# Expert weights loaded once an expert and copied per tile, output stores awaited by VectorE, first-norm loads on a queue of their own

**Profile.** How to read it: one execution, slowest core, us unless ns; L and a number is a source line. 1 busy time by engine, 2 the same in 40 slices (tenths; PEclk the granted TensorE clock), 3 DMA queues, 4 the chain that set the end, 5 groups by cost and what they waited for, 6 DMA issues and landing times. The chain is left out here.

```text
span 6723.0 us, 109009 instructions
## 1 busy us (share of the span) xinstructions
PE 4425.0 (66%) x22321; PEld 2740.4 (41%) x22368; DVE 4409.4 (66%) x9246; ACT 2123.9 (32%) x3871; POOL 3340.0 (50%) x3127
## 2 busy tenths in 40 slices
PE   6999988875333333366666665566666663999873
PEld 3455543332000000144444444444444342777751
DVE  8999988888999999766666665444444355111126
ACT  0000024445999999411211112100000000333222
POOL 1000027664555555477777774477777745111135
PEclk9999999998666666588888887777777766999985
DMA  0000026665000100155666656344444543888852
GB/s 6 17 9 10 9 52 148 145 147 128 30 27 27 31 27 27 41 99 97 97 96 96 96 96 93 126 155 148 152 153 151 210 112 122 272 274 271 264 169 80
DMA packets 367985, 724.35 MB, mean 108 GB/s; under 512 B 77240, under 2 KB 222142, under 8 KB 359712
## 3 DMA queue, kind: packets, MB, share of 16 engines
q0 software_dynamic: 144624, 351.35, 25.8%
q1 hardware_dynamic: 216080, 340.13, 15.4%
q10 hardware_dynamic: 7200, 32.03, 1.2%
HBM read 504.82 MB, written 187.10 MB: 103 GB/s over the span
## 5 line engine op out<-in xcount | busy, mean ns | idle before, releaser
L112 POOL DMA_INDIRECT slots_by_target<-pay,target_slot x831 | 948.4, 1141 | 669.3 <-PE OE L966 431.2
L1043 POOL DMA_INDIRECT rowsS<-hyperedge_rows,idxS x928 | 1013.2, 1092 | 340.4 <-issue 281.0
L1500 POOL DMA_INDIRECT rows<-h_table,idxT x880 | 914.3, 1039 | 394.8 <-issue 249.9
L1520 PE MATMUL pm<-rows,ohT 128*128 128x257 f32 x1760 | 679.9, 543 | 434.7 <-DVE big L1581 410.3
L966 PE MATMUL OE<-Pb,xs 128*32 128x512 f32 (+1 forms) x2352 | 410.9, 863 | 738.5 <-DVE xs L830 738.5
L1581 DVE TENSOR_TENSOR big<-big,pm 128x257 f32 x880 | 372.2, 423 | 713.7 <-issue 458.5
L1520 PEld LDWEIGHTS pm<-rows,ohT 128*128 128x128 f32 x1760 | 427.5, 266 | 664.1 <-issue 593.9
L1096 PE MATMUL pmS<-rowsS,ohS 128*128 128x256 f32 x1856 | 633.5, 501 | 86.8 <-DVE rowsS L1217 78.6
L448 PE MATMUL placed_sums<-onehot_tile,onehot_row 128*128 128x464 f16 x3328 | 670.8, 360 | 0.3 <-DVE onehot_tile L515 0.3
L656 PE MATMUL running<-onehot_edge,onehot_node 128*128 128x512 bf16 (+1 forms) x2738 | 542.1, 352 | 131.5 <-SPq L588 109.9
L811 DVE SCALAR_TENSOR_TENSOR Pb<-negative_b,ai,low 128x1251 f32<-128x1251 f32 x392 | 584.6, 1510 | 14.3 <-ACT low L897 14.3
(11 more groups left out here) (337 smaller groups left out, 7244.3 us busy)
## 6 DMA issues: line engine op xcount, KB each, us to landing
w<-in_L_gnn_w_dram SPq DMA_DIRECT2D x322, 512.0 KB
expert_inputs<-zeroE SPq DMA_DIRECT2D x64, 1024.0 KB
log_counts<-snap POOLq DMA_DIRECT2D x49, 625.5 KB, 5.2
negative_log_counts<-log_counts ACTq DMA_DIRECT2D x49, 625.5 KB, 3.3
negative_log_counts<-no_edge POOLq DMA_DIRECT2D x49, 625.5 KB
log_counts_in<-negative_log_counts SPq DMA_DIRECT2D x49, 625.5 KB, 3.8
xt<-expert_inputs SPq DMA_DIRECT2D x161, 128.0 KB, 2.8
expert_outputs<-ye POOLq DMA_DIRECT2D x161, 128.0 KB, 3.8
```

The lines of the kernel that those rows point to most:

```text
L112: self.pool.indirect_dma_start(self.table[:, :], bass.IndirectOffsetOnAxis(ap=self.slot[:, c:c + 1], axis=0), self.pay[:, c, :], None, bou ...
L1043: pool.indirect_dma_start(rows[:, n % B, q, :], None, k.OEB[:, :], bass.IndirectOffsetOnAxis(ap=idx[:, n * Q + q:n * Q + q + 1], axis=0), ...
L1500: pool.indirect_dma_start(rows[:, n % B, q, 0:FEAT], None, k.H[:, :], bass.IndirectOffsetOnAxis(ap=idx[:, n * Q + q:n * Q + q + 1], axis=0 ...
L1520: pe.matmul(pm[:, q, 0:FEAT + 1], oh[:, u, q, :], rows[:, u, q, :], start=True, stop=True).then_inc(s_mm, 1)
```

**Starting point.**

| | us |
|---|---|
| median of 3 runs | 6747.68 |
| the runs | 6726.24, 6747.68, 6759.04 |
| profiled execution | 6724.62 |
| its span (first to last instruction) | 6723.0 |
| TensorE busy | 4425.0 (66%) |
| VectorE busy | 4409.4 (66%) |
| ScalarE busy | 2123.9 (32%) |
| POOL busy | 3340.0 (50%) |

**Computes.**

```python
x = _layernorm(x + _L0_gnn_ref(x, edge_index, ...), axis=-1)          # the first norm
h = feats * rsqrt(deg_out)[:, None]
m = segment_sum(h[src], dst) * rsqrt(deg_in)[:, None]
x = m @ W_gc + b_gc + (feats @ W_res + b_res)
vals, idx = top_k(x @ Wg + bg, 2); gates = softmax(vals)
h  = rows of x sorted by expert                                        # at most 1024 an expert
h1 = gelu(einsum('ecd,edh->ech', h, w1) + b1[:, None, :], approximate=False)
h2 = einsum('ech,ehd->ecd', h1, w2) + b2[:, None, :]
core = sum over the two choices of gate * h2
y = x + core, normed over the rows, then layer norm
```

**Patch.** In the first norm xc has four buffers. SyncE issues only loads: the first four at once, then each as its buffer is used. The stores of H move to POOL, behind its clearing of big2, with the waits for their landing.

In routing, SyncE also loads b1 and b2, stores the parts of b2, and reads the finished table into a row that stays (`etabr`); TensorE turns b1 behind its last product; VectorE saves the running tile count of the experts (`eends`), splits b2 between the table and the gates, and copies the turned b1 at its end.

In the experts, SyncE loads the weights of each expert once, into one of four resident buffers (`w1r`, `w2r`, `b2r`). For expert e it first waits until the last tile of expert e - 4 has been copied (`eends` holds the tile count up to it), then issues three loads, then waits until expert e - 1 has landed and counts `s_ready` up. For each tile VectorE copies w1 and b2, and ScalarE copies w2, from the resident buffer into working buffers (two each for w1 and w2). POOL loads xt: it waits until tile t is turned, loads t + 4, then stores t, without a wait for a landing. VectorE waits by itself until store t - 2 has landed. Each of the four reads the table for itself.

```diff
-        xc = sb("xc", [P, 2, K, FEAT], F32)
+        XB = 4
+        xc = sb("xc", [P, XB, K, FEAT], F32)
...
         @block.sync
         def _(sp):
             def load(r):
-                u = r % 2
-                if r >= 2:
-                    sp.wait_ge(s_used, r - 1)
+                u = r % XB
+                if r >= XB:
+                    sp.wait_ge(s_used, r - XB + 1)
...
-            def store(r):
-                sp.wait_ge(s_h, (r + 1) * K)
-                sp.dma_start(rows(k.H, r, K), hs[:, r % 2, :, :]).then_inc(s_st[r % 2], 16)
             load(0)
...
             load(1)
...
-            for r in range(NR):
-                if r + 2 < NR:
-                    load(r + 2)
-                store(r)
-            sp.wait_ge(s_st[0], 16 * ((NR + 1) // 2))
-            sp.wait_ge(s_st[1], 16 * (NR // 2))
+            for r in range(2, NR):
+                load(r)
         @block.gpsimd
         def _(pool):
             pool.wait_ge(s_e, 32)
...
             pool.memset(k.big2[:, :, :], 0.0).then_inc(s_gi, 1)
+            for r in range(NR):
+                pool.wait_ge(s_h, (r + 1) * K)
+                pool.dma_start(rows(k.H, r, K), hs[:, r % 2, :, :]).then_inc(s_st[r % 2], 16)
+            pool.wait_ge(s_st[0], 16 * ((NR + 1) // 2))
+            pool.wait_ge(s_st[1], 16 * (NR // 2))
...
-                dve.wait_ge(s_x[r % 2], 16 * (r // 2 + 1) + (16 if r == NR - 1 else 0))
-                o(dve.tensor_tensor(y, y, xc[:, r % 2, :, :], ALU.add))
+                dve.wait_ge(s_x[r % XB], 16 * (r // XB + 1) + (16 if r == NR - 1 else 0))
+                o(dve.tensor_tensor(y, y, xc[:, r % XB, :, :], ALU.add))
...
+            sp.dma_start(b1r[:, :], k.b1[:, :]).then_inc(s_b, 16)
+            sp.dma_start(b2r[:, :], k.b2[:, :]).then_inc(s_b, 16)
             for r in range(2, NR):
                 load(r)
             sp.wait_ge(s_tab, 1)
...
+            sp.wait_ge(s_b2, 1)
+            sp.dma_start(k.b2parts[:, :, :], b2p[:, :, :]).then_inc(s_out, 16)
             sp.wait_ge(s_out, stored)
+            sp.dma_start(k.etabr[:, :], k.etab[:, :]).then_inc(s_row, 16)
+            sp.wait_ge(s_row, 16)
...
+            pe.wait_ge(s_b, 32)
+            pe.wait_ge(s_x3T, NTILE)
+            for c in range(HID // P):
+                last = pe.transpose(p3[:, 0, c * E:(c + 1) * E], b1r[:, c * P:(c + 1) * P], k.ident[0:E, 0:E])
+            last.then_inc(s_bt, 1)
...
+            o(dve.tensor_copy(k.eends[:, :], e3[:, 1, :]))
+            dve.wait_ge(s_b, 32)
+            o(dve.tensor_copy(b2p[:, 0, :], b2r[:, :]))
+            o(dve.tensor_tensor(b2r[:, :], b2r[:, :], b2p[:, 0, :], ALU.subtract))
+            o(dve.tensor_copy(b2p[:, 1, :], b2r[:, :]))
+            o(dve.tensor_tensor(b2r[:, :], b2r[:, :], b2p[:, 1, :], ALU.subtract))
+            o(dve.tensor_copy(b2p[:, 2, :], b2r[:, :]))
+            dve.sem_inc(s_b2, 1)
...
+            dve.wait_ge(s_bt, 1)
+            o(dve.tensor_copy(k.b1T[:, :, :].rearrange("p c e -> p (c e)"), p3[:, 0, 0:HID // P * E]))
...
-        B = 4
-        tab = sb("etab", [1, 4 * P], I32)
...
-        b1T = sb("b1T", [P, HK, EXPERTS], F32)
-        w1 = sb("w1", [P, B, 2, HID], F32)
-        w2 = sb("w2", [P, B, HK, FEAT], F32)
+        B, NB = 4, 4
+        tab, b1T = k.etabr, k.b1T
+        w1r = sb("w1_resident", [P, NB, 2, HID], F32)
+        w2r = sb("w2_resident", [P, NB, HK, FEAT], F32)
+        b2r = sb("b2_resident", [3, NB, FEAT], BF16)
+        w1 = sb("w1", [P, 2, 2, HID], F32)
+        w2 = sb("w2", [P, 2, HK, FEAT], F32)
...
-        b2r = sb("b2r", [EXPERTS, FEAT], F32)
-        b2p = sb("b2_parts", [EXPERTS, 3, FEAT], BF16)
...
-            sp.dma_start(tab[:, :], k.etab[:, :]).then_inc(s_in, 16)
-            sp.dma_start(b1r[:, :], k.b1[:, :]).then_inc(s_in, 16)
-            sp.dma_start(b2r[:, :], k.b2[:, :]).then_inc(s_in, 16)
-            sp.wait_ge(s_in, loaded)
-            sp.wait_ge(s_b2, 1)
-            sp.dma_start(k.b2parts[:, :, :], b2p[:, :, :]).then_inc(s_b2s, 16)
-            sp.wait_ge(s_b2s, 16)
-            def load(t, u, i):
-                e = sp.value_load(tab[0:1, bass.ds(t, 1)], min_val=0, max_val=EXPERTS - 1)
-                at = sp.value_load(tab[0:1, bass.ds(t + 2 * P, 1)], min_val=0, max_val=SLOTS // P)
-                sp.wait_ge(s_y, t + 1)
-                sp.sem_inc(idle["sp"], 1)
-                sp.dma_start(xt[:, u, :], k.xbuf[bass.ds(at * P, P), :]).then_inc(s_lx[u], 16)
-                sp.dma_start(w1[:, u, :, :], k.w1[bass.ds(e, 1), :, :].rearrange("a (c p) n -> p (a c) n", p=P)).then_inc(s_ld[u], 16)
-                sp.dma_start(w2[:, u, :, :], k.w2[bass.ds(e, 1), :, :].rearrange("a (c p) n -> p (a c) n", p=P)).then_inc(s_ld[u], 16)
-                sp.dma_start(b2[:, u, :], k.b2parts[bass.ds(e, 1), :, :].rearrange("a j n -> (a j) n")).then_inc(s_ld[u], 16)
-            tiles(sp, load)
+            for e in range(EXPERTS):
+                u = e % NB
+                if e >= NB:
+                    end = sp.value_load(k.eends[0:1, e - NB:e - NB + 1], min_val=0, max_val=MT)
+                    sp.wait_ge(s_c1, end * 2 + 1)
+                    sp.sem_inc(idle["sp"], 1)
+                    sp.wait_ge(s_c2, end + 1)
+                    sp.sem_inc(idle["sp"], 1)
+                sp.dma_start(w1r[:, u, :, :], k.w1[e, :, :].rearrange("(c p) n -> p c n", p=P)).then_inc(s_ld[u], 16)
+                sp.dma_start(w2r[:, u, :, :], k.w2[e, :, :].rearrange("(c p) n -> p c n", p=P)).then_inc(s_ld[u], 16)
+                sp.dma_start(b2r[:, u, :], k.b2parts[e, :, :]).then_inc(s_ld[u], 16)
+                if e:
+                    sp.wait_ge(s_ld[(e - 1) % NB], 48 * ((e - 1) // NB + 1))
+                    sp.sem_inc(s_ready, 1)
+            sp.wait_ge(s_ld[(EXPERTS - 1) % NB], 48 * ((EXPERTS - 1) // NB + 1))
+            sp.sem_inc(s_ready, 1)
...
-            def hidden(t, w, loaded):
+            def hidden(t, w):
...
-                pe.wait_ge(s_ld[w], loaded)
+                pe.wait_ge(s_c1, t * 2 + 3)
...
                 pe.wait_ge(s_yc, t + 1)
+                pe.wait_ge(s_c2, t + 2)
                 pe.wait_ge(s_g, t + 3)
...
+            act.sem_inc(s_c2, 1)
             def body(t, u, i):
                 e = act.value_load(tab[0:1, bass.ds(t, 1)], min_val=0, max_val=EXPERTS - 1)
+                act.wait_ge(s_ready, e + 1)
+                act.wait_ge(s_y, t + B - 1)
+                act.sem_inc(idle["act"], 1)
+                act.activation(w2[:, u % 2, :, :], w2r[:, bass.ds(e % NB, 1), :, :].rearrange("p a c n -> p (a c) n"),
+                               ACT.Copy).then_inc(s_c2, 1)
                 act.wait_ge(s_h, t + 3)
-                act.wait_ge(s_y, t + B - 1)
...
                 for c in range(HK):
...
-            tiles(act, body)
+            with act.Fori(0, MT // B) as i:
+                for u in range(B):
+                    body(i * B + u, u, i)
+            body(MT - 1, 0, MT // B)
...
+            dve.sem_inc(s_c1, 1)
+            def weights(t, u):
+                e = dve.value_load(tab[0:1, bass.ds(t, 1)], min_val=0, max_val=EXPERTS - 1)
+                dve.wait_ge(s_ready, e + 1)
+                dve.wait_ge(s_h, t + 1)
+                dve.sem_inc(idle["dve"], 1)
+                dve.tensor_copy(w1[:, u % 2, :, :], w1r[:, bass.ds(e % NB, 1), :, :].rearrange("p a c n -> p (a c) n")).then_inc(s_c1, 1)
+                dve.tensor_copy(b2[:, u % B, :], b2r[:, bass.ds(e % NB, 1), :].rearrange("p a n -> p (a n)")).then_inc(s_c1, 1)
...
-            def outputs(t, u):
+            def outputs(t, u, stored):
                 dve.wait_ge(s_y, t + B + 1)
-                dve.wait_ge(s_yfree, t + 1)
+                if stored is not None:
+                    dve.wait_ge(s_st[u % 2], stored)
+                    dve.sem_inc(idle["dve"], 1)
...
-            rows(0, 0)
-            rows(1, 1)
-            with dve.Fori(0, MT // B - 1) as i:
+            for t in range(2):
+                rows(t, t)
+                weights(t, t)
+            for t in range(B):
+                rows(t + 2, t)
+                weights(t + 2, t + 2)
+                outputs(t, t, 16 * (t // 2) if t >= 2 else None)
+            with dve.Fori(1, MT // B - 1) as i:
                 for u in range(B):
...
-                    outputs(i * B + u, u)
+                    weights(i * B + u + 2, u + 2)
+                    outputs(i * B + u, u, i * (8 * B) + 16 * (u // 2))
             for t in range(MT // B * B - B, MT):
...
-                outputs(t, t)
+                    weights(t + 2, t + 2)
+                outputs(t, t, 16 * (t // 2))
         @block.gpsimd
         def _(pool):
-            pool.sem_inc(s_yfree, 2)
-            def store(t, u, stored):
+            def load(t, u):
+                at = pool.value_load(tab[0:1, bass.ds(t + 2 * P, 1)], min_val=0, max_val=SLOTS // P)
+                pool.dma_start(xt[:, u, :], k.xbuf[bass.ds(at * P, P), :]).then_inc(s_lx[u], 16)
+            def store(t, u):
```

(70 more changed lines are left out.)

16 lines of the change are left out of this document (removed).

**Estimate beforehand.** The prediction took POOL's serial stores to bound the experts and xc waits the first norm. Savings of 105.1 + 7 + 3.3 + 27.5 = 142.9 us gave 6581.7, then 6593 us with half the gap to the median; range 6555 to 6665.

**After the run.** Change in run time: -2.4%.

| | before | after | forecast |
|---|---|---|---|
| median, us | 6751.88 (4 runs) | 6583.91 (4 runs) | 6593 |
| lowest to highest | 6726.24 to 6759.04 | 6576.75 to 6590.24 | 6555 to 6665 |
| profiled execution | 6724.62 | 6590.24 | 6581.7 |

The ratio is 0.9758 with a 95% interval of 0.9729 to 0.9787: faster, by 168 us in the medians and 134.4 in the profiled executions, and inside the range. The first view is the one of the earlier trace rows, in the kernel after, with the same columns: the experts from the turn of tile 3 to the last output, the quiet stretch, and the first norm.

What follows compares the result with a forecast made beforehand.

Steps and rivals of the forecast that it cites:

- The total: Whole kernel: 142.9 us saved off the profiled execution, giving 6581.7, and a median of 6593 us.
- The chain of stores: Experts: POOL's one store at a time sets the 4.88 us step; without that wait and with less traffic, TensorE's 4.14.
- The steps: Experts: 159.5 steps of 4.22 us, allowing for low clock and late landings; 105.1 us saved.
- Rival (a): Experts: POOL held or xt late, steps of 4.5 us, 98 us saved in all, 6626 to 6650; chance 0.20.
- The added work: Experts, per tile: VectorE 2.7 us, ScalarE 2.6 (3.9 in the fourth), costed at nothing under TensorE's 4.14.
- The held issue: Experts: VectorE's w1 copy may delay a POOL issue by up to 1.1 us; 3.4 us still under 4.14.
- Start and first norm: Experts' start: early preparation saves 7 us (5 to 9); first norm: xc waits go, 27.5 us saved, 28.3 at most.
- The end: End of the experts: last store issued 3.7 us earlier, about 1 us after TensorE's end; 3.3 us saved.
- Rival (b): Experts: the wait only moves, steps stay 4.88 us, 37.8 us saved, 6687 to 6710; chance 0.08.
- Rival (c): Experts: ScalarE reloads its table at each Copy/Gelu switch, 5.6 us a tile, 77 slower, 6802 to 6825; chance 0.07.

Runs made afterwards that it cites:

- e1: Kernel before with VectorE instead of POOL waiting for store landings, weights still loaded for every tile; 6619.47 us, ratio 0.9796.
- e6: Kernel before, serial stores kept, only the first halves of w1 and w2 loaded for each tile, the others zeros; 6610.08 us, ratio 0.9816.
- e8: Kernel after with a Gelu ahead of ScalarE's loop and xt loaded from ScalarE's queue, POOL only storing; 6571.72 us, ratio 0.9759.
- e5: Kernel after with one Gelu of a single column ahead of ScalarE's loop; 6582.49 us, ratio 0.9773.
- e10: Kernel after with one more VectorE copy within SBUF, 128x2048 f32, in each tile; 6597.05 us in one execution.
- e9: Kernel after with ScalarE's copy of w2 done as Exp, needing another table than Gelu; 6698.25 us in one execution.
- e3: Kernel before with the new first norm alone; 6702.24 us, ratio 0.9937.
- e7: Kernel before with VectorE waiting for the stores and the new first norm, weights still loaded for each tile; 6593.92 us, ratio 0.9791.
- e2: Kernel after with POOL waiting for each store's landing again and signalling VectorE; 6745.25 us, ratio 0.999.
- e4: Kernel after with the first norm's part undone, so routing and experts alone; 6610.28 us, ratio 0.9786.

**Why the prediction was right, point by point.**

**The total.** The stages gave 147.9 us for 142.9, and that closeness is partly luck: the steps gave 8.3 more than forecast and the first norm 2.0, and the end 4.8 less. The execution profiled came 8.5 us over the forecast one (6590.24 for 6581.7), since the 13.2 of scatter outweigh those 5.0, and the median 9 under 6593.

**The chain of stores.** Right, and shown: e1 removes it alone and reaches steps of 4.22. The forecast gave its credit to the whole change, and held that traffic falling by half would bring landings to their shortest. They fell from 3.8 to 2.5 us, but e1 shows that this was not needed, and e6 that it would have been enough by itself. What the forecast did not say is that the two halves of the change are redundant in the steps.

**The steps.** Forecast 4.22 us, measured 4.17: 113.4 saved for 105.1. The allowance for late landings was a little large, and the low clock that it also allowed for was over before the turn of tile 3: the granted clock is 1.00 in all the steps counted. Rival (a) was true in small: 23 of 160 steps are over 4.2 us. Seven of them end with a turn that begins at most 0.23 us behind the landing of its xt, and the step behind each of the seven is long as well. xt is issued 5.3 us ahead of its turn, not the 6.3 that "about 2 us into step t" had left, and its longest landing behind the first tiles grew from 5.1 to 5.5. In e8, where it has 8.7 us, no step is long. At 4.14 throughout, as e8 has it, another 4.5 us were to be had, not the 45 of the rival's price.

**The added work.** w1's copy was taken as 1.1 us, scaled from a cast of 256 elements; it took 0.694. The mis-sized term is that scaling. w2's copy was right (1.02, measured 1.06), as was b2's bound (0.22). Table loads were forecast as one a pass of the loop and are two; hidden, by e5.

**The held issue.** POOL's store issue rose by 0.31 us in the median, less than the 1.1 allowed, and e10 shows that it is VectorE's copy. By the rule of the Trainium skill (SBUF — State Buffer, "SBUF: two separate sides") this was to be expected, and the trace agrees: 0.847 against 0.542 us. The forecast also read the earlier trace rows as speaking against that page, and this reading went too far. The same page of the Trainium skill says ("Who interferes with whom") that a tensor_tensor with both inputs in SBUF does not hold the writing of descriptors, but does contend with a GpSimd instruction that reads SBUF. The trace agrees with the first half: in the kernel after, POOL issues the plain stores of H, four of seven beside a tensor_tensor of 2.02 us, and none takes over 1.02 us, where two that no VectorE instruction overlaps take 0.92 and 0.93:

```profile
L1330 POOL DMA_DIRECT2D h_table<-h_rows x7: 923/931/1018, 4188.9 to 4244.1; - x7
```

The scatter at 5626.97, which took 4.04 us beside one as in the earlier trace rows, differs in that it reads its slots from SBUF (scatter_slot); that this is what held it is likely by the second half, and no run tests it.

**Start and first norm.** 7.1 for 7 and 29.5 for 27.5. The forecast's "28.3 at most" was too low a bound: 28.5 us of waits for xc went, and behind VectorE's last work the stage ends 1.5 sooner (18.3 us for 19.8), where the forecast had set aside a cost of 1 for POOL's last store. TensorE's granted clock rose to 0.84 of full speed from 0.76.

**The end: the term that failed.** "I take 3.3" rested on the time of the last store's issue. That came 1.2 us behind TensorE's end, nearly as said; but what ends the stage is POOL's drain after the landing, and this grew from 4.05 to 8.96 us. The forecast had read the earlier trace rows as if the 6.4 us from issue to the next stage were landing alone. With the drain as it was, 3.4 us would have been saved.

**Rival (b)** did not occur: ye waits for no store, and the waits for an expert to be ready are four, of 4.2 us in all. **Rival (c)** did not occur either: with Copy beside Gelu the table is loaded twice in a pass of four tiles, and not at each switch. The Trainium skill (ScalarE: Activation LUTs, "Table sets: the hidden batching unit") says that copy is in every set, and the trace agrees in that four tiles share their loads. Its price was wrong: 5.6 us a tile was a sum with a register load and two waits that in e9 lie beside ScalarE's own work; the step is 4.88 and the stage as long as before (814.0 for 814.4). It would have cancelled the gain in the experts, and not made the kernel slower.

**What to carry to other kernels.**

When an engine waits for a landing on an in-order queue, reckon the loop as landing plus hand-over against the step, and ask first whether a second transfer may be in flight: that was worth 109 us of the experts' stage here, and all the rest 10 more. Two remedies for one chain don't add, so test each alone before paying for both. And look at what stands between the last landing and the barrier: a drain of 4 to 9 us lay there, and it grew when a second kind of transfer moved to that queue.

**What the runs showed of the hardware.**

**In the experts POOL's drain goes with what it issued there.** At the end of the experts it is 4.05 us where POOL issued 161 DMAs (before, e1, e3, e6, e7 and e8), and 8.96 to 9.04 where it issued 322 (after, e2, e4, e5, e9 and e10). e8 against e5 moves 161 loads from POOL to ScalarE and nothing else: 8.96 to 4.05. The count of DMAs is no rule for other stages, though. With 98 scatters the drain is 8.06 to 8.07 us at the end of routing, and with 98 gathers 42.8 at the end of the last phase, the same in all twelve profiles; in the first norm it is 11.6 where POOL issues none (before; it ends long ahead of the barrier there) and 0.62 where it issues seven (after). In the kernel after, the last phase has

```profile
L2111 POOLq DRAIN  x1: 42792/42792/42792, 6500.2 to 6500.2; - x1
```

What POOL does in that time no row tells.

**With the waits the low clock went too.** TensorE's busy time for the same 4301 instructions fell from 701.12 to 663.96 us. The sixteen products behind the wait of 2.83 us in the earlier trace rows took 2.98 us, at a granted clock of 0.64 of full speed over that stretch, a part of it at 1.2 GHz; in the kernel after sixteen take 1.95 at 2.4 GHz, and the clock is 1.00 for the whole 664.78 us. A part of the gain on the steps is this, at most some 16 us of the 113.4 ((1 - 0.98) x 778.19). Not every wait goes with it: in e9 TensorE waits for ScalarE for 112 us in all, 158 of 160 times for 0.6 to 0.9, and the granted clock over the steps is 1.00.

**A store's landing under load.** At a DMA share of 0.97 (e1) it took 5.5 us in the median, at 0.84 (before) 3.8, at 0.61 (e6) 3.1, at 0.49 (after) 2.5, for the same 128 KB.
